# Attention scores, maxima and weighted values in 64-column tiles; row sums spread by a ones matmul; output projection once an image

### What is the reference?

```python
xn  = groupnorm(x, 32 groups) * gn_scale + gn_bias
qkv = w_qkv @ xn + b_qkv                     # per image: 4 heads x (q, k, v) x 64 channels x 4096
w   = softmax(q.T @ k / 8)                   # 4096 x 4096 for each image and head
a   = v @ w.T                                # 64 x 4096 for each head
x1  = x + w_proj @ a + b_proj                # 256 x 256 projection over all heads
```

### What was edited?

- Every matmul of scores, maxima and weighted values gets 64 weight columns and writes one half of the partitions. The scores of a chunk are split into two halves of 64 keys, a unit into two halves of 64 queries. The weighted values are split by queries: one half of `pvo` has the first 256 queries of the block, the other half the last 256, both chunks added into the same 64 rows.
- The row sums are added over partitions and spread in one step by a matmul with 64 columns of ones; VectorE then takes reciprocals of 128x256 in two pieces.
- The normalised values of all heads are kept in O (in the place of Y), and the projection runs once for each image, behind its last head (`outputs`), through four PSUM banks, with K = 256 in two matmuls; VectorE adds bias, projection and x in one instruction. The first head of the second image waits for it.
- The copies and the initial sums on GpSimd (wp_head, Y) and two loads of w_proj fall away, and TensorE's loop over blocks is unrolled.

```diff
-SUM_SLOT, INV_SLOT = 2, 3
-PROJ_SLOTS = (5, 7)
+SUM_SLOT, INV_SLOTS, NORM_SLOT = 2, (3, 4), 5
+QB = TB // 2
+PIECE = QB // len(INV_SLOTS)
+N_PROJ = NTB * KT
+PROJ_BANKS = 4
+SUM_AT = 4
...
-            for b in range(B):
-                pool.wait_ge(b_out_ready, b + 1)
-                pool.wait_ge(y_added, b * NH * NTB * KT + KT)
-                for k in range(KT):
-                    last = pool.tensor_scalar(Y[:, k, :], X[:, b, k, :], 1.0, b_out[:, k:k + 1], ALU.mult, ALU.add)
-                last.then_inc(y_init, 1)
-                with pool.Fori(0, NH) as h:
-                    hh = h + b * NH
-                    pool.wait_ge(y_added, hh * (NTB * KT) + KT)
-                    pool.wait_ge(weights_loaded, 16 * 5)
-                    pool.tensor_copy(wp_head[:, :], wproj2[:, ds(h, 1), :].rearrange("p a o -> p (a o)"))\
-                        .then_inc(head_wp_ready, 1)
-                    with pool.Fori(0, NTB) as tb:
-                        sums(hh * NTB + tb)
+            with pool.Fori(0, B * NH * NTB) as g:
+                sums(g)
...
                 def copy_out(g):
 
+                    act.wait_ge(o_norm_ready, g * 2 + 2)
                     act.wait_ge(pv_done, pvs(g, NPAIR - 1))
-                    act.activation(o_raw[:, :], pvo[:, :], ACT.Copy).then_inc(o_copied, 1)
+                    act.activation(o_raw[:, :], pvo[:, 0:QB], ACT.Copy).then_inc(o_copied, 1)
...
                         if tail and i == TAIL_AT:
-                            invert(g_last)
+                            for piece in range(len(INV_SLOTS)):
+                                invert(g_last, piece)
                         if tail and i == TAIL_AT + 1:
-                            normalise(g_last)
-                        if tail and 0 <= i - TAIL_AT - 2 < KT:
-                            add_out(g_last, NTB - 1, i - TAIL_AT - 2, to)
+                            normalise(g_last, h - 1, NTB - 1)
...
-                def invert(g):
-                    dve.wait_ge(total_turned, g + 1)
-                    dve.reciprocal(inv_cols[:, :], misc[:, 0:SUBS]).then_inc(inv_ready, 1)
-
-                def normalise(g):
+                def invert(g, piece):
+                    dve.wait_ge(total_spread, g + 1)
+                    cols = slice(piece * PIECE, (piece + 1) * PIECE)
+                    dve.reciprocal(inv[:, cols], misc[:, cols]).then_inc(inv_ready, 1)
+
+                def normalise(g, h, tb):
+
                     dve.wait_ge(o_copied, g + 2)
-                    dve.wait_ge(inv_spread, g + 1)
-                    dve.tensor_tensor(o_norm[:, :], o_raw[:, :], misc[:, :], ALU.mult).then_inc(o_norm_ready, 1)
-
-                def add_out(g, tb, m, to):
-
-                    dve.wait_ge(proj_ready, g * KT + (m + 1))
-                    y = Y[:, m, ds(tb * TB, TB)]
-                    dve.tensor_tensor(to[:, m, ds(tb * TB, TB)], misc[:, :], y, ALU.add).then_inc(y_added, 1)
-
-                def step(g, tb, tail, turn, to, spare=None):
+                    dve.wait_ge(inv_ready, g * len(INV_SLOTS) + len(INV_SLOTS))
+                    rows = slice(h % 2 * DH, (h % 2 + 1) * DH)
+                    for half in range(2):
+                        src = slice(half * DH, (half + 1) * DH)
+                        dve.tensor_tensor(O[rows, h // 2, ds(tb * TB + half * QB, QB)], o_raw[src, :], inv[src, :],
+                                          ALU.mult).then_inc(o_norm_ready, 1)
+
+                def add_out(b, n):
+
+                    i, m = n // KT, n % KT
+                    dve.wait_ge(proj_ready, b * N_PROJ + n + 1)
+                    xx = X[:, b, m, i * TB:(i + 1) * TB]
+                    dve.scalar_tensor_tensor(xx, bank[n % PROJ_BANKS][:, :], b_out[:, b, m:m + 1], xx, ALU.add,
+                                             ALU.add).then_inc(y_added, 1)
+
+                def step(g, h, tb, tail, turn, spare=None):
...
-                        if tail and j == SUM_SLOT:
-                            invert(g + (-1))
-                        if tail and j == INV_SLOT:
-                            normalise(g + (-1))
-                        if tail and j in PROJ_SLOTS:
-                            add_out(g + (-1), tb + (-1), PROJ_SLOTS.index(j), to)
+                        if tail and j in INV_SLOTS:
+                            invert(g + (-1), INV_SLOTS.index(j))
+                        if tail and j == NORM_SLOT:
+                            normalise(g + (-1), h, tb + (-1))
...
+                def outputs(b):
+                    g = (b + 1) * NH * NTB - 1
                     all_sums(g)
-                    invert(g)
-                    normalise(g)
-                    for m in range(KT):
-                        add_out(g, tb, m, to)
+                    for n in range(N_PROJ):
+                        if n == SUM_AT:
+                            for piece in range(len(INV_SLOTS)):
+                                invert(g, piece)
+                            normalise(g, NH - 1, NTB - 1)
+                        add_out(b, n)
+                        if b > 0 and 0 < n <= KT * (NTB - 1):
+                            i, k = (n - 1) // KT, (n - 1) % KT
+                            dve.wait_ge(y_added, b * N_PROJ + n)
+                            dve.bn_stats(stats1[:, k, b, i, :], X[:, b, k, i * TB:(i + 1) * TB]).then_inc(early_stats, 1)
 
...
-                    prepare(b * NH, 0, tail=b > 0, to=X[:, 0, :, :])
-                    if b > 0:
-                        layer0_image(0)
-                    dve.wait_ge(y_init, b + 1)
-                    for h in range(NH - 1):
-                        steps(b * NH + h, Y)
-                        prepare(b * NH + h + 1, h + 1, tail=True, to=Y)
-                    steps(b * NH + NH - 1, X[:, b, :, :], next_stats(b))
-                tail_alone(B * NH * NTB - 1, NTB - 1, X[:, B - 1, :, :])
-                layer0_image(B - 1)
+                    for h in range(NH):
+                        prepare(b * NH + h, h, tail=h > 0)
+                        steps(b * NH + h, h, next_stats(b) if h == NH - 1 else None)
+                    outputs(b)
+                    layer0_image(b)
...
+                    if b > 0 and not tail:
+                        pe.wait_ge(y_added, b * N_PROJ)
...
                         if tail and i == TAIL_AT:
-                            turn_total(g_last)
-                        if tail and i == TAIL_AT + 1:
-                            spread_inverse(g_last)
-                        if tail and 0 <= i - TAIL_AT - 2 < KT:
-                            project(g_last, i - TAIL_AT - 2)
+                            spread_total(g_last)
                     pe.wait_ge(v_copied, (hh // V_HEADS + 1) * NTB)
...
                 def unit(g, tb, u):
 
                     pe.wait_ge(mx_free, g * UNITS + (u + 1))
                     keys = slice(u // SUBS * TB, (u // SUBS + 1) * TB)
-                    pe.matmul(mx[u % 2][:, :], q_hh[:, ds(tb * TB + u % SUBS * P, P)], k_hl[:, keys],
-                              start=True, stop=True).then_inc(mx_ready, 1)
+                    for half in range(2):
+                        last = pe.matmul(mx[u % 2][half * DH:(half + 1) * DH, :],
+                                         q_hh[:, ds(tb * TB + (u % SUBS * P + half * DH), DH)], k_hl[:, keys],
+                                         start=True, stop=True)
+                    last.then_inc(mx_ready, 1)
...
                     cols = ds(tb * TB, TB)
                     for c in range(2):
-                        keys = slice((2 * j + c) * P, (2 * j + c + 1) * P)
-                        pe.matmul(st[j % 2][:, c, :], k_hl[:, keys], q_hh[:, cols], start=True, stop=False)
-                        last = pe.matmul(st[j % 2][:, c, :], k_h1[:, keys], q_lm[:, cols], start=False, stop=True)
+                        for k_side, q_side in ((k_hl, q_hh), (k_h1, q_lm)):
+                            for half in range(2):
+                                first_key = (2 * j + c) * P + half * DH
+                                last = pe.matmul(st[j % 2][half * DH:(half + 1) * DH, c, :],
+                                                 k_side[:, first_key:first_key + DH], q_side[:, cols],
+                                                 start=(k_side is k_hl), stop=(k_side is k_h1))
                     last.then_inc(st_ready, 1)
 
                 def weighted_values(g, j, h):
 
                     pe.wait_ge(exp_done, exps(g, j))
                     for c in range(2):
-                        last = pe.matmul(pvo[c * DH:(c + 1) * DH, :], v_sb[:, 2 * j + c, h * DH:(h + 1) * DH], prob[:, j % NBUF, c, :],
-                                         start=(j == 0), stop=(j == NPAIR - 1))
+                        for half in range(2):
+                            last = pe.matmul(pvo[half * DH:(half + 1) * DH, 0:QB], v_sb[:, 2 * j + c, h * DH:(h + 1) * DH],
```

(168 more changed lines are left out.)

### Where does the old version spend its time?

The page is one execution under the profiler, slowest core; times in us unless marked ns, Lnnn a source line. Parts: engine busy times, 40 slices in busy tenths (PEclk is TensorE's granted clock), DMA queues, the critical chain, the costliest instruction groups (busy, mean ns, idle before and its releaser), DMA issues.

```text
span 3769.4 us, 47026 instructions
## 1 busy us (share of the span) xinstructions
PE 3466.1 (92%) x14110; PEld 1279.6 (34%) x14110; DVE 2684.9 (71%) x3994; ACT 1576.0 (42%) x1895; POOL 1977.6 (52%) x948
## 2 busy tenths in 40 slices
PE   5999899999998999999989999999899977768695
PEld 3333233343332333433323334333233322323245
DVE  6777577757776777677767776777677776996854
ACT  3444444454444444544444445444444443343250
POOL 1666366636664666466646663666466662451300
PEclk9999999999999999999999999999999989989897
DMA  2000000000000000000000000000000030000002
GB/s 107 1 0 0 1 1 0 0 1 1 0 0 1 0 0 0 1 1 0 0 1 1 0 0 1 0 0 0 1 1 0 0 46 1 0 0 9 0 1 89
DMA packets 6296, 24.62 MB, mean 7 GB/s; under 512 B 704, under 2 KB 2368, under 8 KB 4160
## 3 DMA queue, kind: packets, MB, share of 16 engines
q1 hardware_dynamic: 6208, 23.47, 2.1%
HBM read 15.08 MB, written 8.39 MB: 6 GB/s over the span
## 4 chain that ended last, share of the span: by engine, by line
PE 82%; DVE 9%; issue 6%; ACT 2%; DVEq 1%; POOL 0%; DMA 0%; SPq 0%; ACTq 0%; POOLq 0%
PE pvo L1538 27%; PE mx L1515 13%; PE st L1530 13%; PE st L1531 12%; PE misc L1561 3%; DVE arena L910 2%; PE st L1478 2%; PE st L1641 2%; PE misc L1553 1%; PE pvo L1496 1%; PE misc L1546 1%; DVE arena L898 1%; PE mx L1790 1%; DVE arena L1094 1%; PE mx L1751 1%
## 5 line engine op out<-in xcount | busy, mean ns | idle before, releaser
L646 ACT ACTIVATE arena<-st 128x1024 f32<-128x1024 f32 x1024 | 1047.9, 1023 | 1508.0 <-PE st L1531 1387.9
L567 POOL TENSOR_TENSOR arena<-arena 128x1024 f32<-128x1024 f32 x640 | 1504.5, 2351 | 328.9 <-ACT arena L646 322.8
L910 DVE TENSOR_REDUCE arena<-mx 128x1 f32<-128x512 f32 x2048 | 1348.8, 687 | 428.5 <-PE mx L1515 422.1
L1538 PE MATMUL pvo<-arena 128*64 128x512 f32 x4096 | 1107.0, 619 | 4.6 <-DVE arena L876 4.5
L1530 PE MATMUL st<-arena 128*128 (+1 forms) x2048 | 786.9, 384 | 6.2 <-ACT arena L630 6.2
L1531 PE MATMUL st<-arena 128*128 (+1 forms) x2048 | 783.3, 382 | 0.0
L1515 PE MATMUL mx<-arena 128*128 128x512 bf16 x2048 | 727.2, 386 | 49.5 <-DVE arena L910 43.8
L563 POOL TENSOR_TENSOR arena<-arena 128x1024 f32<-128x1024 f32 x64 | 150.4, 2350 | 684.2 <-ACT arena L646 684.2
L1515 PEld LDWEIGHTS mx<-arena 128*128 (+1 forms) x2048 | 174.9, 99 | 736.2 <-DVE arena L910 575.1
L1530 PEld LDWEIGHTS st<-arena 128*128 128x128 bf16 x2048 | 201.7, 98 | 468.8 <-issue 300.5
L931 DVE TENSOR_TENSOR arena<-arena 128x1024 f32<-128x1024 f32 x192 | 240.5, 1253 | 166.5 <-ACT arena L646 165.1
(11 more groups left out here) (247 smaller groups left out, 2421.2 us busy)
## 6 DMA issues: line engine op xcount, KB each, us to landing
X<-in_x SPq DMA_DIRECT2D x8, 1024.0 KB, 12.3
out<-X SPq DMA_DIRECT2D x8, 1024.0 KB, 9.2
arena<-in_rel_table SPq DMA_DIRECT2D x8, 364.5 KB, 20.0
arena<-in_w_qkv_t SPq DMA_DIRECT2D x1, 768.0 KB, 11.9
arena<-in_w_proj_t SPq DMA_DIRECT2D x3, 256.0 KB, 13.4
arena<-in_w_t SPq DMA_DIRECT2D x1, 768.0 KB, 4.5
arena<-in_w_out_t SPq DMA_DIRECT2D x1, 256.0 KB, 5.1
arena<-in_k_norm SPq DMA_DIRECT2D x1, 256.0 KB, 9.3
```

The lines of the kernel that those rows point to most:

```text
L567: pool.tensor_tensor(acc_pool[:, :, :], acc_pool[:, :, :], prob[:, j % NBUF, :, :], ALU.add).then_inc(pool_sums, 1)
L646: act.activation(prob[:, j % NBUF, :, :], st[j % 2][:, :, :], ACT.Exp, scale=SCALE0).then_inc(exp_done, 1)
L910: dve.tensor_reduce(part_max[:, u % SUBS, u // SUBS:u // SUBS + 1], mx[u % 2][:, :], AX.X, ALU.max).then_inc(mx_free, 1)
L1538: last = pe.matmul(pvo[c * DH:(c + 1) * DH, :], v_sb[:, 2 * j + c, h * DH:(h + 1) * DH], prob[:, j % NBUF, c, :], start=(j == 0), stop=(j ...
```

### How fast was the old version?

| what | value |
|---|---|
| time, median of 3 | 3773.13 us (3772.67 to 3774.56) |
| the profiled execution: its time, its span | 3771.21 us, 3769.4 us |
| PE busy | 3466.1 us, 92% |
| VectorE busy | 2684.9 us, 71% |
| GpSimd busy | 1977.6 us, 52% |
| ScalarE busy | 1576.0 us, 42% |
| chain that ended last | PE 82%, VectorE 9%, issue 6% |
| 1000 to 1100 us (inside a head) | PE 100.00, VectorE 74.61, GpSimd 62.09, ScalarE 41.57 us busy; granted clock 1.00 |
| one block of 512 queries, from VectorE's timeline | 42.2 us (995.91 to 1038.11) |
| one row maximum on VectorE (128x512 from PSUM) | 687 ns, 2048 of them |
| one GpSimd addition of a pair's exponentials | 2351 ns, 640 of them |
| one VectorE reciprocal of 128x512 / of 128x4 | 3346 ns / 183 ns |

### What was expected?

TensorE was taken to bound the attention. Slots -210, projection -67 and sums -103 make -380 us; given back +30 `prepare`, +80 waits, +15 tails, net about -255: 3515 us, range 3420 to 3670.

### Did it help?

| | before | after |
|---|---|---|
| time, median | 3773.85 us (3772.67 to 3776.26) | 3819.89 us (3819.37 to 3820.3) |
| profiled span | 3769.4 us | 3818.2 us |
| mean granted clock over the span | 0.968 | 0.932 |

What follows compares the result with a forecast made beforehand.

Steps and rivals of the forecast that it cites:

- VectorE's work for a block: VectorE in each block: stays near 31.5 us, additions gone, reciprocals adding about 1.7 us, while the block shrinks from 42 towards 36.
- 1 to 1.5 us a block of waits: Attention blocks: waits from two maxima buffers and GpSimd's 2.35 us a pair, given back as +80 us in all.
- the price of changing between 128 and 64 weight columns: TensorE's slots: 0.09 us going in, 0.08 to 0.15 coming out; one tiling saves 174 to 246 us, say 210.
- The way to slower that the forecast named: TensorE: unhidden 64-column loads pace matmuls at 135 ns, slot 2.16 us, about 3930 us; slower by over 0.2% had chance 0.13.
- preparation and the serial projection: Heads: units alternating with 128-column projections in `prepare` cost an estimated +30 us, serial projection tails +15 us.
- the 300 that the forecast had without the +45: Whole kernel: -380 us on TensorE's path with +80 of waits given back, before +30 for `prepare` and +15 for tails.

### Why the forecast of a faster kernel was wrong

**The main cause.** The change became 1.2% slower because the normalising multiplication, which had read the inverse from PSUM, now reads both operands from SBUF, and then waits for GpSimd's 2.35 us additions: its two halves took 4.5 us a block where their work takes 0.85 us. With the inverse kept in PSUM, and the waits that this needs, the kernel took 3558 us instead of 3820, 0.943 of the time before (this is the mended kernel below). With GpSimd's additions cut to 16 columns, which leaves most of the row sums out, and the operands left in SBUF, the multiplication also came to 0.42 us a half and the steady block to 37.0 us. What the Trainium skill says in "SBUF — State Buffer", section "Who interferes with whom", is this: a VectorE instruction with two SBUF inputs contends with a GpSimd instruction that reads SBUF, and one with at most one such input, outside the two-port modes, does not. The traces agree, with 2247 ns for a half with two SBUF inputs beside GpSimd and 416 ns with one.

**The step that failed.** The forecast put VectorE's work for a block at some 31.5 us as before, with the additions gone and the reciprocals added, and, from that and from GpSimd's pace, 1 to 1.5 us a block of waits, +80 us in all. It counted elements and did not ask where the operands lay and what GpSimd did meanwhile. VectorE was busy 34.0 us in a block after, against 30.5 us in the mended kernel; the waits and the lower clock came to 7.5 us a block (42.57 us, where 35.1 stream; the sum stands below). Worse than the length of the multiplication was its place: it sits among the maxima whose two buffers TensorE needs, and TensorE runs in program order. So TensorE stood idle 3.5 us, and then ran 3.2 us in one block and 5.7 us in the next at a granted clock of 0.50, the lower level of 1.2 GHz, before it was back at 1.00; for the clock the forecast's sum had no term at all. Wait and lower clock took the 5 us that a block should have gained.

**The tiling was right.** The forecast read 0.17 to 0.24 us a slot as the price of changing between 128 and 64 weight columns; the slot went from 1.98 to 1.72 us, and back to 1.98 when scores and maxima alone were given 128 columns again (3955 us in all). "TensorEngine Tiling (Array Packing)" in the Trainium skill, "Key Properties", says that changing the tiling mode drains the engine; the 0.25 us for two changes a slot agree with it, though no row shows the drain itself.

**The weight loads were no danger.** The way to slower that the forecast named, twice as many weight loads that do not hide, did not come: eight score matmuls still go through in 0.86 us, though a load of 64 columns takes 114 ns on average, against 98 ns before for one of 128, and a matmul comes every 108 ns. The direction was lost in a way that the forecast did not list.

**The other waits came out a little longer.** The forecast gave 1 to 1.5 us a block to waits for maxima and GpSimd. In the mended kernel a steady block took 37.1 us, against an estimated 35.1 that stream (slots of 5 x 1.72, 2.16 with two units and 10 x 2.37 us with three, and 0.6 for spreading the sums and turning the maxima): 2.0 us.

**The heads were undersized.** For preparation and the serial projection +45 us were forecast. In the mended kernel the intervals over a head's preparation cost +61 us and the stretch behind the last head +19 us; the stretch before the first copy gave 4 us back. The interval over the turn of the images alone went from 90.0 us to 116.7 in the changed kernel and to 120.8 in the mended one. The inner ones hang on GpSimd: with its additions short they took 81.2 to 86.9 us instead of 87.1 to 93.1. Some 3.5 us of that, in six heads, is the same hold-up as the main cause, on VectorE's own additions of exponentials, and keeping the inverse in PSUM leaves it. The heads are most of why the mended kernel gained 215 us and not 255: its intervals from block to block gained 289 us, near the 300 that the forecast had without the +45, but the rest cost 76 us. (The intervals over the preparations hold slots too, whose saving is inside the 76.)

### What carries over to other kernels?

When an operand moves from PSUM to SBUF, price the instruction again with what GpSimd does at that time, not by its elements; a small VectorE instruction that takes as long as a GpSimd instruction is the sign to look for. Where TensorE works in program order through a pair of buffers, as here, a late VectorE instruction between two reductions can cost nearly its full delay, and a stretch at the lower clock on top (3.5 us of wait, then 3.2 to 5.7 us at 0.50). Here it was enough to keep the reciprocal in PSUM until its use, with three waits changed to match, to avoid both.

### What did the runs show of the hardware that was not expected?

The sign was there before the change. VectorE's groups of the kernel before, a subtraction of two SBUF operands of 4 elements, the old normalisation with one operand in PSUM, and a cast of 4 elements:

```profile
L921 DVE TENSOR_TENSOR arena<-arena 128x4 bf16<-128x4 f32 x64 | 128.0, 2000 | 2.2
...
L949 DVE TENSOR_TENSOR arena<-arena,misc 128x512 f32<-128x512 f32 x64 | 44.1, 688 | 36.0 <-PE misc L1553 35.8
...
L919 DVE CAST arena<-arena 128x4 bf16<-128x4 f32 x64 | 11.3, 177 | 2.2
```

Four elements took 2000 ns, 512 took 688: the first waited for GpSimd (it started at 1035.94 and ended at 1038.21, a GpSimd addition ran from 1035.82 to 1038.17), off the path. In the changed kernel that subtraction took 178 ns: in the blocks looked at it starts just between two additions (at 1039.51, the next addition at 1039.52), so it seems that which instruction starts first decides. It comes to that place because the cast before it ends with the addition (268 ns on average, against 177 before). So instructions with one SBUF operand can be held up as well: the cast, and the copy of 1024 elements, which took 1396 ns after the change and 694 ns with GpSimd's additions short. What sets these two apart from the multiplication with one operand in PSUM, no run shows. And TensorE's granted clock was 0.50 for 3.16 us behind the wait of 3.5 us, while it had stayed at 1.00 through two waits of 0.2 us earlier in the same block.
